# Evacuation and exponential ahead of the tanh in ScalarE's step

### What is the reference?

```python
xn = layernorm(x)
# attention with relative positions, on layernorm(xn) * gamma + beta
AC = einsum('bihd,bjhd->bhij', q + u, k)
BD = relative_shift(einsum('bihd,jhd->bhij', q + v, p))
attn = softmax((AC + BD) / sqrt(128))       # 16 heads of 8
att = (attn @ val) @ Wf + bf
# mixture of 8 experts, two chosen per row, on xn
h = silu(xn @ W1[e]) * (xn @ W3[e])         # 344 hidden columns
ffn += cw[:, e] * (h @ W2[e])
out = x + att + ffn
```

### What was edited?

In each step of ScalarE's loop, the tanh of an expert's gate now stands behind the evacuation of a block of position scores and the exponential of the step's unit, where it stood ahead of both. No instruction is added or removed.

```diff
             for step in range(0, LAST + 1):
-                for kind, j in pieces.get(step - 1, []):
-                    if kind == "gate":
-                        gate(j)
                 if step in evac_at:
                     evac_scores(evac_at[step])
                 if step < UNITS:
                     softmax_exp(step)
+                for kind, j in pieces.get(step - 1, []):
+                    if kind == "gate":
+                        gate(j)
                 if step - 1 in K_AT:
                     hold_high(K_AT[step - 1], "k")
```

### What did one profiled run look like?

How to read it: one execution, slowest core, us unless ns; L and a number is a source line. 1 busy time by engine, 2 the same in 40 slices (tenths; PEclk the granted TensorE clock), 3 DMA queues, 4 the chain that set the end, 5 groups by cost and what they waited for, 6 DMA issues and landing times.

```text
span 202.8 us, 5163 instructions; the slowest of 8 cores (196.5 to 202.8 us)
## 1 busy us (share of the span) xinstructions
PE 181.0 (89%) x1824; PEld 121.9 (60%) x1824; DVE 154.9 (76%) x332; ACT 140.5 (69%) x262; POOL 127.2 (63%) x174
## 2 busy tenths in 40 slices
PE   7597898999797999998969999999899899998893
PEld 2243446665664667664656586765577577766782
DVE  0738987999969378958976977878968877789661
ACT  2664474899577665887659866867769756589761
POOL 8276038386737381989895985979796846355200
PEclk9969999999998799999999999999999999999998
DMA  5975015392796592507253517053204260000001
GB/s 134 252 205 204 0 83 130 102 286 32 132 251 138 115 319 91 208 1 268 45 208 107 207 42 272 3 209 94 116 5 164 45 208 2 3 2 0 3 3 52
DMA packets 8320, 24.05 MB, mean 119 GB/s; under 512 B 1192, under 2 KB 4456, under 8 KB 6248
## 3 DMA queue, kind: packets, MB, share of 16 engines
q1 hardware_dynamic: 8008, 23.45, 38.9%
q10 hardware_dynamic: 288, 0.28, 0.6%
HBM read 15.06 MB, written 8.67 MB: 117 GB/s over the span
## 4 chain that ended last, share of the span: by engine, by line
PE 43%; POOL 16%; DVE 13%; DMA 12%; issue 9%; ACT 5%; DVEq 0%; POOLq 0%; ACTq 0%
PE bank L757 7%; PE bank L715 6%; DMA scratch<-bdw 6%; PE bank L700 5%; PE bank L769 5%; PE bank L686 4%; DMA bdr<-scratch 4%; POOL hl L404 2%; DMA acc<-x 2%; PE bank L671 2%; PE bank L738 2%; POOL hh L401 2%; PE bank L674 2%; POOL xn L382 2%; PE bank L627 2%
## 5 line engine op out<-in xcount | busy, mean ns | idle before, releaser
L533 ACT ACTIVATE bdr<-bdr,nmax 128x512 f32<-128x512 f32 x64 | 46.3, 723 | 15.8 <-DVE nmax L987 15.1
L994 DVE TENSOR_TENSOR PTl<-bank,PTh 128x512 f16<-128x512 f32 x64 | 43.7, 685 | 1.5 <-ACT PTh L538 1.2
L538 ACT ACTIVATE PTh<-bank 128x512 f16<-128x512 f32 x64 | 37.7, 591 | 7.2 <-PE bank L715 6.8
L715 PE MATMUL bank<-tab,bdr 128*128 128x128 f32 x256 | 38.9, 275 | 0.6 <-ACT bdr L533 0.5
L757 PE MATMUL bank<-xnT,w 128*128 128x512 f16 (+1 forms) x144 | 36.4, 390 | 1.6 <-DVE placed L949 1.3
L715 PEld LDWEIGHTS bank<-tab,bdr 128*128 128x128 f32 x256 | 29.1, 140 | 10.3 <-issue 5.1
L987 DVE CUSTOM_DVE_ANT_0 bdr<-bank,placed 128x512 f32<-128x512 f32 x32 | 22.1, 691 | 14.3 <-PE bank L700 13.5
L686 PE MATMUL bank<-slot_k,slot_qu 32*128 32x512 f16 x64 | 24.6, 384 | 6.1 <-DVE nmax L987 4.9
L404 POOL TENSOR_TENSOR hl<-hb,hh 128x512 f16<-128x512 f32 (+1 forms) x24 | 27.8, 1159 | 2.0
L401 POOL TENSOR_SCALAR hh<-hb 128x512 f16<-128x512 f32 (+1 forms) x24 | 14.8, 616 | 19.6 <-DVE hb L1030 18.7
L987 DVE CUSTOM_DVE_ANT_0 bdr<-bank,bdr 128x512 f32<-128x512 f32 x32 | 21.9, 685 | 6.0 <-PE bank L686 4.3
(11 more groups left out here) (141 smaller groups left out, 346.5 us busy)
## 6 DMA issues: line engine op xcount, KB each, us to landing
scratch<-bdw SPq DMA_DIRECT2D x8, 1026.0 KB, 8.3
bdr<-scratch SPq DMA_DIRECT2D x8, 1024.0 KB, 5.4
wstage<-W SPq DMA_DIRECT2D x8, 344.0 KB
w2stage<-W SPq DMA_DIRECT2D x8, 128.0 KB
trig_sb<-trig SPq DMA_DIRECT2D x1, 640.0 KB, 9.7
enc<-encoded SPq DMA_DIRECT2D x1, 513.0 KB, 10.6
w2stage<-W SPq DMA_DIRECT2D x8, 44.0 KB
tab<-table SPq DMA_DIRECT2D x1, 320.0 KB, 7.1
```

The source lines that it names most:

```text
L533: act.activation(e, e, ACT.Exp, bias=nmax[:, k % GU:k % GU + 1], scale=-1.0).then_inc(s["exp_done"], 1)
L538: act.activation(PTh[:, k % PTR, :], turned_bank(k)[:, :], ACT.Copy).then_inc(s["hi_made"], 1)
L715: mm = pe.transpose(turned_bank(k)[:, c * P:(c + 1) * P], scores_of(k)[:, c * P:(c + 1) * P], idf)
L994: V.tensor_tensor(PTl[:, k % PTR, :], turned_bank(k)[:, :], PTh[:, k % PTR, :], ALU.subtract).then_inc(s["lo_made"], 1)
```

### How long did it take before?

| what | before |
|---|---|
| median of 3 runs | 204.67 us (203.92 to 205.13) |
| the profiled execution, its time and span | 204.59 us, 202.8 us |
| PE busy | 181.0 us, 89% |
| DVE busy | 154.9 us, 76% |
| ACT busy | 140.5 us, 69% |
| POOL busy | 127.2 us, 63% |
| tanh L544, 24 times | 599 ns each |
| exponential L533, 64 times | 723 ns each |
| evacuation L522, 32 times | 600 ns each |

### What was predicted before the run?

TensorE was taken to set the pace, busy for 89% of the span. 204.67 + 1.8 for the late tanh - 0.5 for the earlier evacuation gave 206.0 us, put at 205.8 as idle time absorbs part; range 203.3 to 208.2.

### Did it help?

Slower: a run takes 4.3% more time than it did.

| what | before | after |
|---|---|---|
| median, comparison of both | 204.29 us (6 runs) | 213.19 us (6 runs) |
| ratio | 1 | 1.043, 95% interval 1.038 to 1.048 |
| span of the slowest core, profiled execution | 202.8 us | 211.6 us |
| spans of the eight cores | 196.5 to 202.8 us | 204.1 to 211.6 us |
| mean granted clock, by core | 0.966 to 1.000 | 0.941 to 0.975 |

The change made the kernel 4.3% slower, 8.9 us by the medians. Some executions of every kernel, of the one before too, ran with one die disturbed; the ratios, and the means over cores that follow, leave them out.

What follows compares the result with a forecast made beforehand.

Steps and rivals of the forecast that it cites:

- the mechanism and the size of one delay: At 97 us, the exponential holds up the tanh: tanh 1.5 us later, VectorE's product about 0.8 us.
- term for the late tanh: Where VectorE waits for the tanh, delay passes on: about 0.6 us at 109.60, 151.61 and one more place, 1.8 us.
- The gain: TensorE's wait for an evacuated score bank, 1.5 us in two waits, shrinks; 0.5 us credited.
- The rival: ScalarE runs ahead, TensorE loses small waits, VectorE's slack hides the late tanh: 203.2 us; faster was given 0.22.

### Why was the prediction wrong?

The prediction was 205.8 us with a range of 203.3 to 208.2; the kernel went from 204.3 to 213.2 us, in the direction that was thought likeliest, but by 8.9 us, where 1.1 us above the 204.7 us of before was forecast.

**Main cause.** The exponential, put ahead of the tanh, waits for VectorE's row maximum, and takes the tanh with it. VectorE, in order, then stands at the product behind the tanh, and the next sum, which frees TensorE's score bank, comes late. With the evacuation alone put ahead, the time was 0.990 of before, and the change differs from that kernel only in the exponential's place; with both ahead, but the exponential taken from the unit before so that its wait for the maximum fell to 0.6 us, it was 1.004, against 1.043 for the change. With the exponential alone put ahead it was 1.060, but there the evacuation stood behind the exponential and was late as well. That the late tanh acts only through VectorE's wait at the product fits a pair of kernels whose VectorE products come a step later, where that wait is gone: 1.098 with the tanh behind and 1.105 with it ahead. That the next sum carries the delay on to TensorE is read from traces: in core 1, at a step where both kernels had the full clock, the sum behind one such product started 0.76 us later after the sum before it, and TensorE's scores waited 0.97 us for it instead of 0.22. How much goes this way, and how much by the late product itself, was not separated by a run; the waits below are the only measure.

**Right: the mechanism and the size of one delay.** The prediction took one tanh of the kernel before, at 97 us, and said that the tanh would come 1.5 us later and the product 0.8 us. Counted from the start of the unit's sum (97.35 before, 98.91 after), the tanh went from -0.17 to 1.35 us, 1.5 later, and the product from 1.20 to 1.96 us, 0.76 later.

**Wrong: how many times it counts.** The forecast of 205.8 us had a term for the late tanh. It allowed 0.6 us at three places, 1.8 us in all, from two tanhs on the chain of before and the five waits of VectorE for the tanh. After the change VectorE waits 19 times and 14.5 us between 30 and 190 us, instead of five times and 2.9 us. The chain of before shows where a tanh was already critical, not where one becomes so. The step that failed is this term of 1.8 us for three places: it took the other jobs for ones where VectorE is late anyway or the delay is absorbed. The delay was there job by job in the trace of before. As an estimate from its rows: an exponential can start 0.72 us after the start of its unit's sum, but not before ScalarE is free (0.50 us later where an evacuation stands ahead), the tanh 0.63 us behind it and no sooner than its gate matmuls allow, and the product 0.61 us after that. Worked out for the 23 jobs between 30 and 190 us, this makes VectorE wait 18 times by more than 0.2 us, 13.7 us in all. TensorE's waits for the maximum grew from 4.9 to 8.4 us, and those for the product at its angle matmuls from 0.7 to 2.0 us, together 4.8 us on the slowest cores, where the sum had 1.8.

**Wrong: the clock had no term.** A straight line through spans and granted clocks of the cores reaches the full clock at 197.3 us for the kernel before (88 cores' spans) and at 201.5 us for the changed one (32): 4.2 us come from waits at equal clock, with an uncertainty of about 1.3 us, as no core of the changed kernel kept the full clock. The rest is the clock: the slowest core of a run has on average 0.971 before and 0.946 after, and by the slopes of the two lines (182 and 165 us for a whole unit of clock) that is 5.2 and 9.0 us, 3.8 us more. 4.2 and 3.8 make 8.0 us, beside 7.6 us between the mean spans of the slowest cores, 203.3 and 210.9 us. That these drops follow TensorE's idle pieces is shown in the middle of the kernel: with 54 zero matmuls at the waits, the stretches of 3.4 us at 1.2 GHz between 50 and 184 us went from 22 to none over the eight cores. The kernel before had 5. How much of the 3.8 us the filling would give back is open, since two cores then fell to 1.2 GHz for 17 us near the end, and the time was 1.051 of before. The split between waits and clock is thus a fit to the spread of the cores, not a measurement of each alone. The Trainium skill, in "TensorE: Matmul & The Clock Gate", section "A second HAM failure mode: psum-queue depth-cycling", describes short idle pieces between groups of matmuls, frequent enough to make the clock swing between its two levels. The trace agrees: in core 3 no idle piece of TensorE just ahead of the three drops was over 1.5 us.

**The gain: its size by luck.** The prediction credited 0.5 us for an earlier evacuation, and TensorE's wait for an evacuated score bank fell from 1.5 to 0.9 us on the side of the weight loads. But with the evacuation alone put ahead this wait stayed at 1.4 us in every core, so the fall is not shown to come from the earlier evacuation. That kernel took 0.990 of the time of before (0.981 to 0.998), and the lines through its cores end at 197.1 us, against 197.3: no gain is shown at equal clock.

**The rival.** The prediction's other outcome was that ScalarE, freed of its wait for the gate matmuls, runs ahead, and the kernel takes 203.2 us. ScalarE did not run ahead: the gap in front of the tanh went, and the wait in front of the exponential grew from 14.6 to 32.8 us between 30 and 190 us. The gap was moved, not filled.

### What carries over to other kernels?

Before an instruction is put ahead of another on an in-order engine, ask what it waits for, not only what it takes: here the exponential's 0.72 us cost about 0.4% (interval -0.1 to 0.8), its wait about 4%. Count the cases that become critical by the slack of each (here the start of VectorE's product against the end of the late tanh, job by job, which gave 18 waits for the 19 that came), not by those that lie on the chain of before. And where TensorE is the engine in the lead, a new idle piece of it may cost a second time, through its clock.

### What was not expected of the hardware?

- Idle pieces of 0.5 to 1.5 us were followed by 3.4 us at 1.2 GHz, at the same three places of the program in seven of eight cores. The eighth had the same idle pieces and fell at the third place only.
- Filling these places kept the clock at 2.4 GHz there, but then two cores had 17 us at 1.2 GHz near the end of the same program, where the changed kernel had had at most 3.4 us. Six cores in two kernels without any filler, with VectorE's products one step later, had the same 17 us there.
- Cores of one program in one execution differ by 7.5 us in span (204.1 to 211.6 us); the mean clocks, 0.975 and 0.941, account for most of it by the slope of the line above (0.034 times 165 is 5.6 us).
